# A local attention whose mask is added by VectorE with the maximum, and a sink attention whose first maxima go ahead of the last rope work

**Trace summary.** One profiled execution on the slowest core, in us unless ns is written; L12 is line 12 of the kernel. 1 busy time (PEld: TensorE's weight loads), 2 busy tenths in 40 slices (PEclk: granted clock), 3 DMA queues, 4 the chain that ended last, 5 costly groups with the idle time before them and its releaser, 6 DMA issues. The chain is left out here.

```text
span 1709.3 us, 32179 instructions
## 1 busy us (share of the span) xinstructions
PE 1225.1 (72%) x10323; PEld 841.3 (49%) x10324; DVE 1114.2 (65%) x2902; ACT 819.2 (48%) x1993; POOL 697.2 (41%) x746
## 2 busy tenths in 40 slices
PE   3699999983488707979797865699989973688500
PEld 1465656663266504646464543466666652466400
DVE  4888888866655436666767544888888857555322
ACT  1465656562444305757575631556565651444200
POOL 0715141410277556464734002524233310477475
PEclk9899999995599958989998977899999985699855
DMA  3500000000033811010100000000000000144722
GB/s 104 187 2 2 2 2 2 1 2 25 16 99 99 76 33 25 14 26 14 25 14 13 2 0 0 1 2 1 1 2 2 1 2 25 48 98 97 59 53 65
DMA packets 59899, 52.99 MB, mean 31 GB/s; under 512 B 13426, under 2 KB 51956, under 8 KB 59764
## 3 DMA queue, kind: packets, MB, share of 16 engines
q0 software_dynamic: 10240, 20.99, 7.8%
q1 hardware_dynamic: 47588, 29.16, 5.8%
q10 hardware_dynamic: 1936, 1.07, 0.2%
HBM read 33.36 MB, written 15.73 MB: 29 GB/s over the span
## 5 line engine op out<-in xcount | busy, mean ns | idle before, releaser
L639 ACT ACTIVATE f_probs<-bank,f_neg_max 128x256 f32<-128x256 f32 (+1 forms) x512 | 200.8, 450 | 60.1 <-DVE f_neg_max L493 59.7
L584 POOL TENSOR_TENSOR f_y<-f_raw,f_scale 128x1024 f32<-128x1024 f32 x32 | 60.9, 1903 | 387.9 <-DVE f_scale L529 387.9
L1116 POOL DMA_INDIRECT f_tile_rows<-rows,f_tile_tokens x192 | 184.1, 959 | 51.6 <-issue 50.3
L500 DVE TENSOR_TENSOR f_p_low<-bank,f_p_high 128x512 f16<-128x512 f32 (+1 forms) x256 | 158.1, 618 | 44.4 <-ACT f_p_high L654 43.3
L778 PE MATMUL bank<-const,f_probs 128*128 128x128 f32 x896 | 152.5, 289 | 20.3 <-ACT f_probs L639 20.0
L493 DVE TENSOR_REDUCE f_neg_max<-bank 128x2 f32<-128x512 f32 (+1 forms) x256 | 156.1, 614 | 1.9 <-PE bank L762 1.9
L654 ACT ACTIVATE f_p_high<-bank 128x512 f16<-128x512 f32 (+1 forms) x256 | 140.9, 550 | 32.9 <-PE bank L778 30.4
L1200 DVE COPY f_tile_actT<-bank 128x128 f32<-128x128 f32 x192 | 56.0, 292 | 137.6 <-PE bank L1164 134.5
L797 PE MATMUL bank<-f_v_low,f_p_high 128*128 128x65 f16 x896 | 111.1, 197 | 36.0 <-DVE f_p_low L500 35.4
L1159 PE MATMUL bank<-w_up,f_tile_rowsT 128*128 x384 | 136.0, 438 | 0.0
L1184 ACT ACTIVATE f_tile_rowsT<-bank,col 128x128 f32<-128x128 f32 x192 | 70.6, 368 | 120.8 <-PE bank L1152 117.4
(11 more groups left out here) (295 smaller groups left out, 3438.3 us busy)
## 6 DMA issues: line engine op xcount, KB each, us to landing
expert_rows<-f_tile_y SPq DMA_DIRECT2D x192, 64.0 KB
w_up<-in_L_ffn_W_up SPq DMA_DIRECT2D x2, 2048.0 KB, 12.0
f_tile_rows<-rows,f_tile_tokens POOLq DMA_INDIRECT x192, 2.6
rows<-f_rms_rows SPq DMA_DIRECT2D x8, 256.0 KB, 2.6
l_own_a<-l_dup SPq DMA_DIRECT2D x16, 128.0 KB, 2.3
l_fetched_rows<-expert_rows,l_slots POOLq DMA_INDIRECT x64, 2.6
f_c_rows<-expert_rows,route_slot POOLq DMA_INDIRECT x64, 2.5
out_dram<-x SPq DMA_DIRECT2D x1, 1024.0 KB, 5.1
```

What stands on the lines that cost most here:

```text
L500: dve.tensor_tensor(p_low[:, n % 2, 0:m // P, :], turned[n % 2][:, 0:m].rearrange("p (j q) -> p j q", q=P), p_high[:, n % 2, 0:m // P, :], ...
L639: last = act.activation(probs[:, n % 2, h, 0:w], scores[n % 4][:, h * w:(h + 1) * w], ACT.Exp, bias=neg[:, blk, col:col + 1])
L1116: pool.indirect_dma_start(out=rows[:, j, :], out_offset=None, in_=g.rows_dram, in_offset=bass.IndirectOffsetOnAxis(ap=idx[:, j:j + 1], axi ...
```

**Old kernel.**

| What | Value |
|---|---|
| time, median of 3 | 1709.0 us (1708.79 to 1709.67) |
| the profiled execution: its time, its span | 1711.1 us, 1709.3 us |
| TensorE (PE) busy over the span | 1225.1 us (72%) |
| VectorE (DVE) busy | 1114.2 us (65%) |
| ScalarE (ACT) busy | 819.2 us (48%) |
| GpSimd (POOL) busy | 697.2 us (41%) |
| pairs of local attention, first to last Exp | 665.1 to 970.2 us, 128 pairs |
| local maxima (L1503): idle before them, for the scores | 39.8 us, 45 times |
| local Exps (L1729): idle before them, for the maximum | 30.2 us, 31 times |
| scores in local attention (L1856), TensorE's weight load idle for the Exps | 21.7 us, 38 times |

**Task.**

```python
# local attention: B = 4 sequences of L = 512, H = 16 heads of E = 8, blocks of W = 128
scores = jnp.einsum('bhnre,bhnse->bhnrs', qb, kc) / np.float32(np.sqrt(E))   # kc: previous and own block, 256 keys
band = (s >= r + 1) & (s <= r + W)
first = band & (s >= W)
mask = jnp.concatenate([first[None], jnp.broadcast_to(band, (nb - 1, W, 2 * W))], axis=0)
scores = jnp.where(mask[None, None], scores, jnp.float32(-1e+30))
attn = jax.nn.softmax(scores, axis=-1)
out = jnp.einsum('bhnrs,bhnse->bhnre', attn, vc)
...
# sink attention: 16 query heads and 4 key/value heads of 64, rotary q and k, window 128
q = _apply_rope(q, sin, cos); k = _apply_rope(k, sin, cos)
logits = jnp.einsum('bhqd,bhkd->bhqk', q, k) / math.sqrt(DH)
logits = jnp.where(mask, -jnp.inf, logits)
lse = jax.nn.logsumexp(logits, axis=-1, keepdims=True)
denom_log = jnp.logaddexp(lse, attn_sink.reshape(1, H, 1, 1))
y = jnp.einsum('bhqk,bhkd->bhqd', jnp.exp(logits - denom_log), v)
```

**Patch.** In local attention the mask's matmul goes. VectorE adds the mask to the scores in the instruction that finds the maximum: one for each head, out = -(scores + mask) into SBUF, with the minimum of out as the result. The Exps read that buffer and write over it, with scale -1. The buffer has three slots instead of two, of which two also hold arrays of the stage of the products. The next scores wait for the maximum, and the maximum for the transposes of three pairs before. In sink attention the last rope sum, the second subtraction of the values and the projection's addition come after the first two maxima of a batch; ScalarE rounds the last chunk after the first two Exps.

```diff
@@ -404,7 +404,7 @@
 
         NEXT_NORM, NEXT_TURN = 1, 4
 
-        VALUES_MADE, VALUES_ADDED, VALUES_LOW = (3, 5), (4, 6), (6, 8)
+        VALUES_MADE, VALUES_ADDED, VALUES_LOW = (3, 5), (4, 6), 5
         VECTOR_SUMS = (0, 1, 7, 9)
         EARLY = 2
         TURNS = {2: (4,), 3: (5,), 5: (6,), 6: (7,)}
@@ -440,7 +440,27 @@
                     at = g.u[:, bass.DynSlice(b * BPS + blk, n), :]
                     dve.tensor_tensor(at, misc[:, 0:n * D].rearrange("p (i d) -> p i d", d=D), at, ALU.add).then_inc(added, 1)
 
-                def rope(b, tail):
+                def add_parts(b, k):
+                    dve.wait_ge(roped_parts, b * NCH + k + 1)
+                    if k - 1 not in VECTOR_SUMS and k:
+
+                        dve.wait_ge(rope_summed, b * NCH + k)
+                    at = rope_a[:, k % ROPES, :]
+                    dve.tensor_tensor(at, at, rope_b[:, k % ROPES, :], ALU.add).then_inc(rope_summed, 1)
+
+                def lower_values(b, h):
+                    dve.wait_ge(v_rounded, b * 2 + h + 1)
+                    dve.tensor_tensor(v_low[:, 2 * h:2 * h + 2, :, 0:DH], biased, v_high[:, 2 * h:2 * h + 2, :, 0:DH],
+                                      ALU.subtract).then_inc(v_parted, 1)
+
+                def rope_rest(b, tail):
+
+                    add_parts(b, NCH - 1)
+                    lower_values(b, 1)
+                    if tail is not None:
+                        add_proj(tail, EARLY)
+
+                def rope(b):
 
                     for k, ch in enumerate(ORDER):
                         dve.wait_ge(qk_made, b * NCH + k + 1)
@@ -451,13 +471,8 @@
                                                  ALU.add, ALU.mult)
                         dve.scalar_tensor_tensor(rope_b[:, k % ROPES, :], bb[:, :], g.qk_bias[:, NCH + ch:NCH + ch + 1], c.sin,
                                                  ALU.add, ALU.mult).then_inc(roped_parts, 1)
-                        if k in VECTOR_SUMS:
-                            dve.wait_ge(roped_parts, b * NCH + k + 1)
-                            if k - 1 not in VECTOR_SUMS and k:
-
-                                dve.wait_ge(rope_summed, b * NCH + k)
-                            at = rope_a[:, k % ROPES, :]
-                            dve.tensor_tensor(at, at, rope_b[:, k % ROPES, :], ALU.add).then_inc(rope_summed, 1)
+                        if k in VECTOR_SUMS and k < NCH - 1:
+                            add_parts(b, k)
                         if k in VALUES_ADDED:
                             h = VALUES_ADDED.index(k)
                             dve.wait_ge(v_made, b * 2 + h + 1)
@@ -467,13 +482,8 @@
                                 last = dve.tensor_tensor(biased[:, j], v_banks[h][:, j * KVH * DH:(j + 1) * KVH * DH].rearrange("p (h e) -> p h e", e=DH),
                                                          c.row_bv.rearrange("p (h e) -> p h e", e=DH), ALU.add)
                             last.then_inc(v_added, 1)
-                        if k + 1 in VALUES_LOW:
-                            h = VALUES_LOW.index(k + 1)
-                            dve.wait_ge(v_rounded, b * 2 + h + 1)
-                            dve.tensor_tensor(v_low[:, 2 * h:2 * h + 2, :, 0:DH], biased, v_high[:, 2 * h:2 * h + 2, :, 0:DH],
-                                              ALU.subtract).then_inc(v_parted, 1)
-                    if tail is not None:
-                        add_proj(tail, EARLY)
+                        if k == VALUES_LOW:
+                            lower_values(b, 0)
 
                 def pairs(b, last):
                     n_link = [0]
@@ -536,6 +546,8 @@
                             take((n - 3) // 2)
                         if 0 <= n - 1 < NP:
                             part_probs(n - 1)
+                        if n == 0:
+                            rope_rest(b, b - 1 if b else None)
                         if n % PAIRS == PAIRS - 1:
                             sink_terms(n // PAIRS)
                         if n > PAIRS and n % PAIRS == 1:
@@ -543,14 +555,15 @@
                         if n > 2 * PAIRS and n < NP and n % PAIRS == 1 and n // PAIRS - 2 < EARLY:
                             add_proj(b, n // PAIRS - 2)
                         if n == NEXT_NORM and not last:
+                            dve.wait_ge(v_parted, b * 2 + 2)
                             rows_norm(b + 1)
                     assert n_link[0] == CHAIN, n_link[0]
 
                 rows_norm(0)
-                rope(0, None)
+                rope(0)
                 for b in range(NB - 1):
                     pairs(b, False)
-                    rope(b + 1, b)
+                    rope(b + 1)
                 pairs(NB - 1, True)
                 add_proj(NB - 1, EARLY)
 
@@ -614,15 +627,18 @@
                         act.wait_ge(mixed, b * NP)
                     act.activation(v_high[:, 2 * h:2 * h + 2, :, 0:DH], biased, ACT.Copy).then_inc(v_rounded, 1)
 
+                def round_chunk(b, k):
+                    act.wait_ge(rope_summed, b * NCH + k + 1)
+                    dst = k_high[:, k, :] if k < KCH else q_high[:, k - KCH, :]
+                    act.activation(dst, rope_a[:, k % ROPES, :], ACT.Copy).then_inc(rope_rounded, 1)
+
                 def round_chunks(b, tail):
 
-                    for k in range(NCH):
+                    for k in range(NCH - 1):
                         if tail is not None:
                             for j in TURNS.get(k, ()):
                                 copy_y(tail, j)
-                        act.wait_ge(rope_summed, b * NCH + k + 1)
-                        dst = k_high[:, k, :] if k < KCH else q_high[:, k - KCH, :]
-                        act.activation(dst, rope_a[:, k % ROPES, :], ACT.Copy).then_inc(rope_rounded, 1)
+                        round_chunk(b, k)
                         if k in VALUES_ADDED:
                             round_values(b, VALUES_ADDED.index(k), tail)
 
@@ -659,6 +675,8 @@
                             exps(n)
                         if 0 <= n - 1 < NP:
                             round_probs(n - 1)
+                        if n == 1:
+                            round_chunk(b, NCH - 1)
                         if n and n % PAIRS == 0:
                             exp_sinks(n // PAIRS - 1)
                         j = n % PAIRS - 5
@@ -770,7 +788,7 @@
 
                             pe.wait_ge(p_parted, b * NP + n - 1)
                         elif n == 0:
-                            pe.wait_ge(v_parted, b * 2 + 2)
+                            pe.wait_ge(v_added, b * 2 + 2)
                         nk = keys(blk) // P
                         for h in range(2):
                             for j in range(nk):
@@ -785,6 +803,7 @@
                         pe.wait_ge(p_parted, b * NP + n + 1)
                         if n == 0:
                             pe.wait_ge(ones, 2)
+                            pe.wait_ge(v_parted, b * 2 + 2)
                         if half == 0 and m:
                             pe.wait_ge(taken, b * NM + m)
                         nk = keys(blk) // P
@@ -1297,8 +1316,8 @@
         own_a = sb("own_a", [P, 4, NCK, SEQ], F16)
         R = 3
         high = sb("high", [P, R, SEQ], F16)
-        z_tok = sb("z_tok", [P, 2, 2 * D])
-        exps_tok = sb("exps_tok", [P, 2, 2 * D])
+        probs = sb("probs", [P, 3, 2, 2 * P])
+        z_tok, exps_tok = probs[:, 0], probs[:, 1]
         floor = hn[:, 0:2, :].rearrange("p i d -> p (i d)")
         feat = sb("feat", [P, BPS, 2 * D])
         vv = sb("vv", [P, BPS, 2, AH, AW])
@@ -1309,7 +1328,6 @@
         PW = KW // PIECES
         prod = sb("prod", [P, PW])
         nd = sb("num_den", [P, 2, AW, AH])
-        probs = sb("probs", [P, 2, 2, 2 * P])
 
         probsT = sb("probs_T", [P, 4, 4, P])
         winT = sb("win_T", [P, SEQ])
@@ -1497,11 +1515,18 @@
 
                 def pairs(b, last):
                     def row_max(n):
+
                         blk, pr = divmod(n, PAIRS)
                         dve.wait_ge(scored, b * NP + n + 1)
+                        if n >= 3:
+                            dve.wait_ge(p_turned, b * NP + n - 2)
                         w = keys(blk)
-                        dve.tensor_reduce(neg[:, blk, pr, :], scores[n % 2][:, 0:2 * w].rearrange("p (h k) -> p h k", h=2),
-                                          AX.X, ALU.max, negate=True).then_inc(maxed, 1)
+                        mask = c.first[:, 0:w] if blk == 0 else c.h("band_x")[:, 0:w]
+                        for h in range(2):
+                            last = dve.tensor_tensor_reduce(out=probs[:, n % 3, h, 0:w], in0=scores[n % 2][:, h * w:(h + 1) * w], in1=mask,
+                                                            scale=-1.0, scalar=3.0e38, op0=ALU.add, op1=ALU.min,
+                                                            accum_out=neg[:, blk, pr, h:h + 1])
+                        last.then_inc(maxed, 1)
 
 
                     def multiply(m):
@@ -1520,6 +1545,7 @@
```

(15 more changed lines are left out.)

**Forecast.** The prediction took local attention to be bound first by TensorE. It subtracted 14 us for local attention and 8 us for sink attention's batch starts: 1709 - 14 - 8 = 1687 us, range 1670 to 1705.

**After the run.** Change in run time: -1.0%.

The changed kernel takes 1691.9 us (1690.2 to 1692.9) against 1709.2 us: 0.9898 of the time before, with a 95% interval of 0.9881 to 0.9915, 17.2 us less. The forecast was 1687 us, with a range of 1670 to 1705 us. The profiled execution of the changed kernel spans 1691.1 us, that of the kernel before 1709.3 us.

What follows compares the result with a forecast made beforehand.

Steps and rivals of the forecast that it cites:

- The bound and the price of the mask: Local attention: TensorE bounds it first; removing the mask's matmul from 128 pairs frees 24 us, of which 14 are taken.
- VectorE's price: Local attention: two operations replace one reduction, 0.1 to 0.17 us more per pair, 13 to 22 us, little reaching the end.
- the 10 us that it took off the 24: Local attention: only 14 of 24 us were counted, as three engines then stand near 1.5 us per pair.
- The scores' earlier start: Local attention: next scores wait only for the maximum, so TensorE has work while ScalarE runs; no size of its own.
- Sink attention: First maxima go ahead of the last rope sum at eight batch starts, 1 us kept each time, 8 us.
- The slower side: Local attention: fused halves take 0.68 us each, VectorE becomes the bound, time ends near 1720 us; slower given 0.14.

**Why the prediction was right in direction and in range, and where its steps failed.**

The change made the kernel 17.2 us faster, 1691.9 against 1709.2 us; 22 us were forecast. The main cause is the mask's matmul that left TensorE in local attention. With this matmul alone left out the whole kernel took 1687.3 us, 21.6 less; the mask's new place on VectorE then took back half of it, so that the local part alone gave 9.7 us. The sink part, the earlier first maxima, took the kernel to 1697.5 us as the only edit.

- **The bound and the price of the mask: right in the main.** The prediction held local attention to be bound first by TensorE and the mask to be worth 24 us of it (0.21 us in 96 wide pairs, half in 32 narrow ones). With the matmul left out, local attention took 284.6 us from its first to its last Exp instead of 305.1: 20.5 of the 24 us reached the end. Of the 24 us it took 14 for the change; 10.3 came. The batches themselves became 13.1 us shorter, and the three stretches between them 2.9 us longer, where TensorE's granted clock over the 10 us behind a batch's last Exp was 0.66 to 0.69, and 0.69, 0.83 and 0.83 before. The forecast had no term for those stretches.
- **VectorE's price: near in size; the step that failed is that little of it would reach the end.** Some 0.1 to 0.17 us more per pair were forecast, 13 to 22 us in all. The trace shows 0.76 to 0.77 us for two fused operations with their reads against 0.68 us for the one reduction, about 0.09 us per pair, 11.5 us over 128 pairs. The prediction expected VectorE's idle time to absorb this; the 10 us that it took off the 24 stood for three engines near 1.5 us per pair and were not worked out. After the change TensorE was busy for 1.52 us per pair, ScalarE for 1.37 and VectorE for 1.28, so it was luck in part that its 10 us came near the 10.2 that the mask's new place took back (294.8 against 284.6 us). With the mask on VectorE and the scores waiting for the Exps as before, local attention took 295.2 us, 10.6 more than with no mask at all. That this is nearly the whole price does not mean that each 0.09 us arrived: with the Exps read from PSUM besides, it took 10.5 us more than with no mask, 7.1 of them in the batches and 3.4 in the stretches between, at a granted clock of 0.68 to 0.71 instead of 0.83 behind the last Exps. The maximum lies between a pair's scores and its Exps. ScalarE's waits for it rose from 25.8 us without a mask to 38.2 with the mask on VectorE and the same wait of the scores, although VectorE is idle for a quarter of the time. That its length counts because it lies on this way is read from the waits, and no run shows it by itself. The other new thing in front of the maximum, its wait for the transposes of three pairs before, ended none of VectorE's idle time: all 23.3 us were ended by the scores.
- **The scores' earlier start: no gain at the end.** The prediction counted on TensorE having work while ScalarE makes the Exps. With the scores of the changed kernel waiting for the Exps again it took 1689.7 us, no more than the change; local attention took 295.2 against 294.8 us. The earlier start gave 3.1 us in the batches (210.1 against 213.2 us) and the stretches between took 2.7 us more (84.7 against 82.0), at the lower clock.
- **Exps out of SBUF: not priced, and not felt at the end.** Two of them took 0.91 us where two from PSUM had taken 0.84 us. The Trainium skill's page "VectorE: DVE Perf Modes" gives ScalarE 224 fixed cycles for a source in SBUF and 172 for one in PSUM, in the section on the TRN2 errata: 43 ns for each at its 1.2 GHz, an estimate. The trace comes near it, with 35 ns for each. Put back to PSUM, with the mask left out of the Exps, they left local attention at 295.1 us: 2.0 us less in the batches, 1.9 more between them.
- **Sink attention: the sum was near, the step was not.** 1 us was to be kept at each of eight batch starts, 8 us. In the traces about 6 us were kept, and nearly all of it ahead of the first batch of each half (3.3 and 2.4 us). At the six other starts the Exps did come 1.9 us sooner, but the four middle batches then ran 2.2 to 3.2 us longer. The prediction had looked at the moved work only. It missed what came next in VectorE's program: the next batch's centring and scaling, which stood there before too, but now met GpSimd's last subtraction (1.43 us instead of 0.68) and held up the fourth maximum. TensorE waited 2.21 us there, 0.71 before, so that the gap of 2.14 us which it had lost in front of the batch's first transposes came back 5 us later. Its granted clock fell: over 8 us that begin within that wait it was 0.57 on average, so mostly at the lower of its two levels, 1.2 and 2.4 GHz:

```profile
150.00:158.00 8.00, 6.57 (x57) 4.58 (x58) 5.05 (x13) 4.79 (x15) 0.00 (x0) 0.57 0.01 2
```

  With these two operations, and the transposes behind them, moved three pairs later, the middle batches took 52.5 us each instead of 54.1 to 55.2, the clock was 1.00 over the first 14 us of the second and third batch (0.76 in the change, 0.78 and 0.88 before), and the kernel took 1682.8 us. So 9 us lay in that order of work.
- **The slower side did not come.** It had each fused half cost 0.68 us and the kernel take 1720 us; 0.42 us were measured, the price of a plain two-operand operation of that width, as forecast. The read of the accumulator (0.08 us) was not in the sum.

What stays open: stages that an edit doesn't touch moved by 2 to 3 us from trace to trace, with TensorE's clock falling at other places. The size of the sink part alone (11.4 us with that part as the only edit, about 6 in the trace of the whole) is therefore not known more closely. Why the clock stayed low for longer between the batches of local attention is open as well.

**What to carry to other kernels.**

To move work off the engine that bounds a stage, ask whether its new place lies in the chain of one item through the engines (here scores, maximum, Exps): here 0.09 us more per pair, 11.5 us in all, went with a stage longer by 10.6 us, however idle the engine looked. Measure a stage together with the stretch behind it: here 3 us won in the pairs by the scores' earlier start were lost again between the batches, at a lower clock. When a stage's start is moved forward, read the engine's program past the moved work to the next long operation that is not urgent, and put that behind the pipeline's first items; here this was worth 9 us, about half of what the change itself gave. A batch that begins sooner has gained nothing until its last item ends sooner too.

**What was new about the hardware.**

- The fused add and minimum ran as an operation of its own: 419 ns on average for 128x256 and 287 ns for 128x128, with PSUM and bf16 in SBUF as sources, each followed by a read of the accumulator:

```profile
L1526 DVE CUSTOM_DVE_ANT_0 l_probs<-bank,const_bf 128x256 f32<-128x256 f32 x192 | 71.6, 419 | 13.1 <-PE bank L1881 13.0
...
L1526 DVE DVE_READ_ACCUMULATOR2_ANT l_neg_max<- 128x1 f32 x256 | 21.2, 83 | 0.0
```

The columns are busy us, mean ns of one, and idle time before with what ended it. In a wide pair of the trace the first read and the second operation both start at 706.71 us, so only the last read of a pair lengthens it.
- A gap of 2.21 us in TensorE's work at a batch's start went with a low clock in the dense pairs behind it, 0.76 over 14 us in two batches and 0.88 in two; the gap and the clock together cost some 2 us per middle batch. Where the next batch's centring stood later and there was no such gap, the clock was 1.00 in the first 14 us of the batch. A gap of this length does not always bring it: of four of 2.1 us in the kernel before, one was followed by 14 us at 1.00.
- In the eight traces much the same work between two batches of local attention took 26.8 to 27.2 us where the granted clock over the 10 us behind a batch's last Exp was 0.83, and 27.5 to 28.3 us where it was 0.66 to 0.73.
